# Bucketed attention: next group's rows normalised one batch earlier, its projection placed before the next scores

**Profiler page.** The page is one execution under the profiler, slowest core; times in us unless marked ns, Lnnn a source line. Parts: engine busy times, 40 slices in busy tenths (PEclk is TensorE's granted clock), DMA queues, the critical chain, the costliest instruction groups (busy, mean ns, idle before and its releaser), DMA issues. The chain is left out here.

```text
span 1676.3 us, 26940 instructions
## 1 busy us (share of the span) xinstructions
PE 1199.5 (72%) x10364; PEld 888.5 (53%) x10365; DVE 1061.5 (63%) x2221; ACT 704.2 (42%) x1107; POOL 414.8 (25%) x412
## 2 busy tenths in 40 slices
PE   4996668859588586785876848699798123876765
PEld 2775545646455465563654624377566112766654
DVE  3664577777677677676767863543398777555531
ACT  3663433534535345344463423344495531232221
POOL 6700000000000000000000000580142802788887
PEclk9998657968878788687796978799898555998997
DMA  7700000000000000000000000000011302333333
GB/s 81 54 5 7 0 1 2 1 1 2 1 2 2 0 1 1 2 1 1 1 1 1 2 1 1 13 0 0 4 45 57 102 4 58 52 57 66 55 56 35
DMA packets 52346, 32.59 MB, mean 19 GB/s; under 512 B 15617, under 2 KB 48385, under 8 KB 52225
## 3 DMA queue, kind: packets, MB, share of 16 engines
q0 software_dynamic: 16128, 15.02, 8.1%
q1 hardware_dynamic: 36096, 15.89, 3.5%
HBM read 17.00 MB, written 13.89 MB: 18 GB/s over the span
## 5 line engine op out<-in xcount | busy, mean ns | idle before, releaser
L1235 POOL CAST at_cp<-at_cn 128x128 f32<-128x128 bf16 x64 | 16.8, 297 | 908.4 <-DVE at_cn L757 706.7
L764 DVE TENSOR_TENSOR at_ee<-ps,at_ee 128x1024 f32<-128x1024 f32 x128 | 150.8, 1219 | 66.4 <-PE ps L967 64.4
L1989 ACT ACTIVATE ex_ht<-ps,ex_bs 128x256 f32<-128x256 f32 x160 | 66.8, 470 | 204.2 <-PE ps L1940 199.8
L1129 ACT ACTIVATE at_ee<-ps 128x2048 f32<-128x2048 f32 x64 | 120.1, 1877 | 75.6 <-PE ps L920 75.3
L1818 POOL DMA_INDIRECT out_dram<-ex_yw,gather_i x80 | 127.9, 1598 | 38.9 <-issue 22.2
L967 PE MATMUL ps<-at_wm,at_ctm 32*128 32x256 f32 x1024 | 109.2, 437 | 29.4 <-DVE at_wm L777 17.2
L920 PE MATMUL ps<-at_qf,at_kf 32*128 32x256 f32 x1024 | 86.9, 458 | 37.4 <-ACT at_ee L1129 22.9
L967 PEld LDWEIGHTS ps<-at_wm,at_ctm 32*128 32x128 f32 x1024 | 72.3, 206 | 57.2 <-DVE at_ee L764 26.2
L1803 POOL DMA_INDIRECT ex_xg<-expert_rows,gather_i x80 | 80.6, 1007 | 87.2 <-DVE gather_i L1853 63.1
L941 PE MATMUL ps<-at_ee,at_cp 128*32 128x256 f32 x1024 | 97.0, 544 | 5.2 <-ACT at_mt L1153 5.2
L676 DVE TENSOR_REDUCE at_hi<-ps 128x64 f32<-128x2048 f32 x32 | 73.3, 2291 | 39.4 <-PE ps L884 39.4
(11 more groups left out here) (301 smaller groups left out, 2719.5 us busy)
## 6 DMA issues: line engine op xcount, KB each, us to landing
out_dram<-x SPq DMA_DIRECT2D x16, 256.0 KB, 2.3
expert_rows<-ro_xh SPq DMA_DIRECT2D x16, 256.0 KB, 2.4
ex_we<-in_ew_dram SPq DMA_DIRECT2D x16, 256.0 KB, 3.3
ex_xg<-expert_rows,gather_i POOLq DMA_INDIRECT x80, 2.5
out_dram<-ex_yw,gather_i POOLq DMA_INDIRECT x80, 3.3
x<-in_emb_dram,f_ids POOLq DMA_INDIRECT x64, 4.7
f_w<-in_W_dram SPq DMA_DIRECT2D x4, 256.0 KB, 3.4
const<-in_consts_dram SPq DMA_DIRECT2D x1, 567.5 KB, 3.8
```

The costliest lines, as they stand in the source:

```text
L764: nc.vector.tensor_tensor(e2, ps[:, j:j + 2, :].rearrange("p b w -> p (b w)"), e2, ALU.mult)\
L1129: nc.scalar.activation(ee[:, b % 2, t, :, :].rearrange("p h w -> p (h w)"), ps[:, 4:8, :].rearrange("p b w -> p (b w)"), ACT.Exp).then_inc ...
```

**Old kernel.**

| what | value |
|---|---|
| median of 3 runs | 1669.84 us (1665.57 to 1680.73) |
| profiled execution, its span | 1678.32 us, 1676.3 us |
| PE busy | 1199.5 us (72%) |
| PEld busy | 888.5 us (53%) |
| DVE busy | 1061.5 us (63%) |
| ACT busy | 704.2 us (42%) |
| POOL busy | 414.8 us (25%) |
| granted TensorE clock, mean | 0.817 |
| one group, 573.10 to 680.25 us | PE 80.39, DVE 78.08, ACT 48.52 us busy |
| one search, 648.38 to 676.08 us | PE 14.48, DVE 20.64, ACT 13.01 us busy |

**Reference program.**

```python
qk = (x @ Wqk).reshape(b, s, H, DH).transpose(0, 2, 1, 3)
v = (x @ Wv).reshape(b, s, H, DH).transpose(0, 2, 1, 3)
rot = jnp.einsum('bhsd,hrdk->bhrsk', qk, rots)
buckets = jnp.argmax(jnp.concatenate([rot, -rot], -1), -1)
order = jnp.argsort(buckets, axis=-1)          # chunks of 64 in this order
...
k = sqk / (jnp.linalg.norm(sqk, axis=-1, keepdims=True) + 1e-06)
scores = jnp.einsum('bhrcwd,bhrcud->bhrcwu', sqk, kk) / jnp.sqrt(jnp.float32(DH))
attn = jax.nn.softmax(scores, axis=-1)         # own chunk and the one before
```

**Patch.** In the six loop groups ScalarE normalises the rows of group g+2 in the third batch, in two halves around the one-hot copies, and no longer in the fourth. In the fourth batch TensorE does the transposes of the projection after the last fill, then attends, then projects, then does the output; the scores of the next batch, which stood between the fills and before the attend, come after that. ScalarE's two exponentials come behind the projection's evictions and the root of the norms. In the search, the squares move from the point before bit 4 to the point marked 8 just ahead of it, the guards from before bit 1 to before bit 2, and the residual from point 8 to before bit 1. The function `project` is split in two, `take_qv` likewise.

```diff
-                                at = {8: lambda: residual(n)}
+                                at = {1: lambda: residual(n)}
                                 if front:
-                                    at[4] = lambda: squares(g + 2)
-                                    at[1] = lambda: guards(g + 2)
+                                    at[8] = lambda: squares(g + 2)
+                                    at[2] = lambda: guards(g + 2)
...
                             elif more:
                                 index(g + 1, 3, 6)
-                                pe.wait_ge(s_keys, (g + 1) * GB + GB)
-                                scores(n + 1, v, 0, 0)
                             fill(n, 2)
                             fill(n, 3)
...
                                 if more:
+                                    pe.wait_ge(s_keys, (g + 1) * GB + GB)
+                                if front:
+                                    project_in(g + 2)
+                                attend(n, u, b)
+                                if front:
+                                    project_out(g + 2)
+                                output(n)
+                                if more:
+                                    if front:
+                                        pe.wait_ge(s_vp, (g + 2) * 2 + 2)
+                                    scores(n + 1, v, 0, 0)
                                     pe.wait_ge(s_exp, (n + 1) * 2 + 1)
                                     scores(n + 1, v, 0, 1)
-                                attend(n, u, b)
-                                output(n)
                                 if front:
                                     pe.wait_ge(s_exp, (n + 1) * 2 + 2)
-                                    project(g + 2)
                                     turn_qk(g + 2)
...
                                 exps(n + 1, b + 1, 1)
+                                if front and b == 2:
+                                    front_in(g + 2, (0,))
                                 take_c(n + 1)
                                 take_windows(n + 1)
+                                if front and b == 2:
+                                    front_in(g + 2, (1,))
...
                                 if front:
-                                    front_in(g + 2)
-                                if more:
-                                    exps(n + 1, 0, 0)
-                                    exps(n + 1, 0, 1)
+                                    take_lt(g + 2)
                                 take_o(n)
                                 if front:
                                     take_qv(g + 2, u)
                                     root(g + 2)
+                                if more:
+                                    exps(n + 1, 0, 0)
+                                    exps(n + 1, 0, 1)
+                                if front:
                                     take_qk(g + 2, u)
```

More of the change, by code:

```diff
@@ L847, in _, with project_in @@
                     def _(pe):
-                        def project(g, at=4):
+                        def project_in(g, at=4):
                             for n in range(2):
@@ L854, in project, with project_out @@
                                 ins.then_inc(s_tp, 1)
+                        def project_out(g, at=4):
                             for n in range(2):
@@ L1060, in _ @@
                         pe.wait_ge(s_qvload, QVLOADS)
-                        project(0)
+                        project_in(0)
+                        project_out(0)
                         pe.wait_ge(s_zero, 9)
@@ L1070, in _ @@
                             if p == 0:
-                                project(1, 0)
+                                project_in(1, 0)
+                                project_out(1, 0)
                                 pe.wait_ge(s_vp, 4)
@@ L1088, in _, with front_in @@
                     def _(act):
-                        def front_in(g):
-                            for n in range(2):
+                        def front_in(g, halves=(0, 1)):
+                            for n in halves:
                                 for t in range(4):
@@ L1096, in front_in, with take_lt @@
                                 ins.then_inc(s_xh, 1)
-                        def take_qv(g, v, at=4):
+                        def take_lt(g, at=4):
                             for n in range(2):
@@ L1102, in take_qv @@
                                                      scale=lncol[:, 0:1], bias=lncol[:, 1:2]).then_inc(s_lt, 1)
+                        def take_qv(g, v, at=4):
                             for n in range(2):
@@ L1202, in _ @@
                         act.wait_ge(s_zero, 6)
+                        take_lt(0)
                         take_qv(0, 0)
@@ L1206, in _ @@
                         front_in(1)
+                        take_lt(1, 0)
                         take_qv(1, 1, 0)
```

**Estimate beforehand.** VectorE's search for the next group's chunks was taken to set the fourth batch's end. Six groups at 4.6 us plus about 1 gave 28.6, taken as 27: 1643 us, 8 times in 10 between 1633 and 1659.

**Outcome.** The edit saved 1.5% of the run time.

The changed kernel took 1651.93 us, the median of 4 runs (1649.08 to 1654.72), against 1674.87 us for the kernel before in the 4 runs now on record (1665.57 to 1680.73). The ratio is 0.9854, its 95% interval 0.9818 to 0.9889.

The account below looks back on a forecast made before the run.

Parts of the forecast that it names:

- The size per boundary: In six groups' fourth batches, VectorE's search was to end near 671.5 instead of 676.08: 4.6 us a group.
- a weighing that ends 1.4 us sooner: TensorE no longer waits for scores between second and third fill, so the search starts about 1.4 us sooner.
- a wait for the squares of 2.2 us instead of 4.3: VectorE's search was to wait about 2.2 us for ScalarE's squares, instead of 4.34, with projection before scores.
- no more wait of 1.1 us for the residual: In VectorE's search, the residual was to find its input ready, instead of waiting 1.10 us for its matmul.
- the last chunk operation: The search's last operation, releasing chunk transposes, then one-hots, then the next group's work; forecast near 671.5 instead of 676.08.
- The seventh: The seventh boundary between groups, forecast to gain about 1 us.
- the sum of the boundaries: Six groups at 4.6 us and about 1 us for the seventh: 28.6 us, taken as 27.
- The competing chain: Table load, exponentials, scores, query and key turns, copies: 16.1 us from the root's end, to 672.0, inside the one-hots' 673.1.
- The way feared for a slower end: Root no sooner than 661.7, key copy ending near 677.8, third batch delayed some 1.5 us in six groups: 1679 us.

**Why the prediction was right, and where its sum was not.**

A boundary here is the stretch between two groups, from the window sum in one group's fourth batch to that in the next group's first; there are seven, and six of them normalise and project.

**The direction and its cause held.** The forecast was 1643 us, 27 us less; measured were 1651.93 us, 22.9 us less by the medians and 24.4 us by the spans of the two traces. Of the 8.9 us between the two times about 5 are the kernel before, whose median rose from 1669.84 to 1674.87 us with a fourth run; the forecast gain was some 4 us too large. That it came so close is in part luck: at the boundaries 4.9 us more were won than forecast, outside them 9.1 us were lost where the forecast had no term. The main cause is the order: in a group's fourth batch TensorE now projects group g+2's rows before it computes the next batch's scores, so the projection, its evictions and the squares of the norms no longer wait behind two exponentials. VectorE's search for the chunk limits, which ends the boundary between two groups, therefore waits 2.0 to 2.2 us for the squares instead of 4.3. With the normalisation put back into the fourth batch and the new order kept, the kernel still had a ratio of 0.9863 (0.9806 to 0.9921) to the kernel before, against 0.9854 for the whole change, and 25.7 of the 33.5 us by which the seven boundaries became shorter. With the normalisation alone moved, the ratio was 0.9923 and the boundaries became 15.3 us shorter. The two overlap, since 25.7 and 15.3 are more than 33.5: both bring the same squares sooner, and both count the two long boundaries told of below. In the four others that normalise, the whole change won 17.7 us, 13.3 with the normalisation back and 6.6 with it alone. The new order without the moved insertions and without the early normalisation, all by itself, was not run.

**The size per boundary was right for most boundaries.** Forecast were 4.6 us for each of six: a weighing that ends 1.4 us sooner, a wait for the squares of 2.2 us instead of 4.3, and no more wait of 1.1 us for the residual (the sum of the output into x). Measured from the start of the search, the forecast also had the squares' wait (2.23 us) and the last chunk operation (24.5 us) right. The four boundaries that had taken 50.1 us before took 45.4 to 46.0. The earlier start of the search was worth nothing alone: with the first scores moved and nothing else, the search began sooner and took 1.34 us longer, ratio 0.9981 (0.9955 to 1.0007). It became worth its time only with the projection ahead.

**Two boundaries gave more.** In two of the six the residual had waited 3.55 us in the kernel before, not the 1.10 us of the group that the sum was made from, and these boundaries had taken 52.8 us. They took 46.0 and 45.5 after, 6.9 and 7.3 us less. The row of one of them before:

```profile
546.50 0.43 DVE L782 TENSOR_TENSOR x<-ps,x 128x256 f32 x1 [3.55 <-PE ps L984]
```

The granted clock goes with it: from the search's start to this row it was 0.59 in both (538.59 to 546.50 and 757.03 to 764.94 us), and the second scores and the attend ahead of the residual took 2.09 and 3.64 us; in the group that the sum was made from it was 1.00 (648.38 to 653.64 us), and they took 1.15 and 1.93. So the 2.7 us by which these two were longer came with a low clock in the trace before. With the first scores moved alone all six took 50.1 to 50.2 us; the new order puts the second scores behind the output, where they can no longer hold up the residual, but how much of the 2.7 us that is worth, and how much is a higher clock, is not shown. The seventh gave 1.6 us where about 1 was forecast. The mis-sized term is the sum of the boundaries: 28.6 us forecast, 33.5 measured.

**What the sum left out: it took all else to stay.** The batches between the boundaries took 400.2 us instead of 393.5, and the next two batches, the first of the eighth group, 2.5 us more. The normalisation moved into the third batch is not seen to be the reason: moved alone it left these stretches at 393.7 us. The clearest case is the three batches of the seventh group, whose code the change does not touch. Before, busy times and granted clock in that stretch:

```profile
904.03:956.27 52.24, 44.99 (x560) 32.25 (x561) 41.38 (x46) 25.85 (x29) 0.53 (x2) 0.90 0.00 1
```

and after:

```profile
873.78:930.77 56.99, 49.70 (x560) 35.48 (x561) 41.90 (x45) 24.56 (x28) 0.53 (x2) 0.79 0.01 1
```

The columns are the stretch, its length, then TensorE, weight loads, VectorE, ScalarE and GpSimd busy (with instructions), TensorE's granted clock, and the DMA share and GB/s. The same 560 matmuls took 4.7 us more of TensorE's time and the stretch 4.75 us more, at a granted clock of 0.79 of full speed instead of 0.90. So of the 33.5 us won at the boundaries, 9.1 are missing in the spans, and 7.2 of these in the seventh and eighth groups, whose code is unchanged.

That these 7.2 us go with the lower clock is borne out by seven traces of the same code, the two kernels' and the five experiments':

| trace | seventh group, three batches: us, granted clock | eighth group, first two batches: us, granted clock |
|---|---|---|
| before | 52.24, 0.90 | 29.20, 0.91 |
| normalisation moved alone | 53.68, 0.88 | 31.04, 0.83 |
| changed, normalisation back | 54.36, 0.84 | 33.42, 0.76 |
| changed, insertions back | 54.46, 0.84 | 30.47, 0.84 |
| search's insertions moved alone | 54.59, 0.84 | 33.43, 0.76 |
| first scores moved alone | 54.95, 0.81 | 31.66, 0.81 |
| changed | 56.99, 0.79 | 31.66, 0.81 |

In both stretches the time rises as the clock falls; where the clock is the same to two digits, the times lie within 0.3 us. That the gain at the boundaries lowered the clock is not shown: the trace before is the shortest of the seven in both stretches, and the kernel with the search's insertions moved alone, which won nothing at its boundaries, lost 6.6 us there. With one trace a kernel, what the change itself cost outside the boundaries stays open.

**The competing chain was under-sized.** The moved exponentials and the turned queries and keys were forecast at 16.1 us from the end of the norms' root, just inside the end of the search. In the group whose rows were read they took 18.3 us (644.84 to 663.18): the second scores took 2.09 us instead of 1.15, the turned queries 3.67 instead of 3.39, the turned keys 3.37 instead of 2.77, and the hand-offs between engines, which had no term, some 0.4 us together. The granted clock was 0.50, 0.50 and 0.56 while these three ran, and 1.00, 0.56 and 0.67 while they ran before: the durations were taken over at the old clock. In three of six boundaries the chunk transposes then came behind the turned keys, and the one-hots stood 1.0 us behind the chunk instead of 0.49. That cost some 0.5 us there and did not undo the gain. The way feared for a slower end, a root no sooner than before, did not come: counted from the start of the search, the root ended after 9.0 us (644.84 less 635.87) instead of 13.3 (661.68 less 648.38).

**The moved insertions are not what gained.** Squares, guards and residual moved within the search alone made the kernel slower, ratio 1.0068, as the residual then stood behind the squares' late wait instead of ahead of it, and that wait grew from 4.3 us to 6.3 and more. With them put back into the changed kernel the ratio was 0.9844, not to be told from the change's own.

**What to carry to other kernels.**

When a chain of small operations waits for a result from a far engine, ask what stands in the queues ahead of that result; putting the producer before work that nobody needs yet was worth more here than moving the consumer or starting the chain sooner. A price taken from one boundary should be held against the others of the trace, as two of six here were 2.7 us longer. And where TensorE's granted clock is below full speed for part of the time, read it beside every duration that goes into a sum: unchanged code took 52.2 us in one trace and 57.0 in another, so a difference of a few us outside the changed stage, seen in one trace of each kernel, is not yet shown to be an effect of the change.

**What was not expected of the hardware.**

Taken over 30 batches of attention, TensorE's busy time grew as the stretch shrank. Before:

```profile
256.61:1024.91 768.30, 568.99 (x6200) 403.53 (x6204) 550.79 (x1029) 336.94 (x433) 15.23 (x58) 0.81 0.01 1
```

and after:

```profile
256.29:1000.24 743.95, 584.03 (x6200) 413.53 (x6204) 550.13 (x1029) 335.17 (x433) 15.18 (x58) 0.80 0.01 1
```

The columns are those of the two rows in the section before. The stretch is 24.35 us shorter and TensorE busy 15.04 us longer with the same 6200 matmuls, at a mean granted clock that hardly moved (0.81 and 0.80). Half of the growth, 7.5 us, lies inside the seven boundaries, which became shorter (207.1 and 214.5 us busy). A reading that fits, though no run tests it, is that the idle time that went had held part of the low clock, which now falls on matmuls.

The same program moves with that clock from one execution to the next. Of 18 runs of the kernel before, the three shortest (1667.4 to 1667.8 us) had a mean granted clock of 0.822 to 0.825, the three longest (1686.6 to 1689.8 us) one of 0.810 to 0.814.

ScalarE changes its table (the set of functions that it can apply) twice in a boundary after the change, for the root and again for the exponential, at 643.28 and 644.85, and each change cost the 1.28 us of the load: the root's activation started 1.30 us after the load for it began, and the exponential 1.29 us. The Trainium skill ("ScalarE: Activation LUTs", section "What ACT_TABLE_LOAD costs") gives 1283 ns for the load, which this trace bears out, and a drain of about 1380 ns more for every switch, which these rows do not show; the measurement decides.
